# Cross-attention and routed FFN on one core: fewer weight parts in the attention loop, two slot tiles at least per expert, gate logits by quarter columns, first rows loaded first

## The chip, the cores and the metric

One core of one Trainium2 chip runs the whole kernel in one launch. The metric is the device time of one execution in microseconds (us); less is better. The timed runs and the profiled execution are separate executions.

## The reference

`x` is (16, 64, 512): 16 batches, 64 channels, 512 points; `ctx` is (16, 64, 128). Two layers, each behind a normalisation of the last axis and each added to `x`:

```python
q = einsum('oc,bcn->bon', Wq, ln(x)); k = einsum('oc,bcm->bom', Wk, ctx); v = einsum('oc,bcm->bom', Wv, ctx)
a = softmax(einsum('bcn,bcm->bnm', q, k) / sqrt(64), axis=-1)
x = x + einsum('oc,bcn->bon', Wskip, ln(x)) + einsum('bnm,bcm->bcn', a, v)

h = ln(x)                                   # 1024 rows of 512
logits = h @ W_gate + b_gate                # 8 experts
_, top = top_k(logits, 2)
y = relu(einsum('bsd,edh->bseh', h, W_e) + b_e)   # (.., 8, 512)
x = x + take_along_axis(y, top[..., None], axis=2).mean(axis=2)
```

Everything is float32. Only the two chosen experts of each of the 1024 rows have to be computed.

## The kernel before

The order of work is written out by hand: one instruction stream for each engine, tied by semaphores (`wait_ge`, `then_inc`). Streams run in order, so an instruction that waits holds all behind it on its engine.

**Attention, eight tiles.** A tile t is two batches, 128 partitions by 512 points. Setup folds Wq and Wk into one matrix (`at_twice`, L664), and turns Wv and Wskip on TensorE (L951, L952), from where VectorE copies them into place (`place_vs`, L666). Per tile: normalise (L581 on VectorE for tiles 0 and 1, L514 on ScalarE after), energies (L888), row maximum (L588, VectorE), exponentials (L488, ScalarE), normalised probabilities (L598, VectorE), their transpose (L907) and its copy (L497, ScalarE), skip product (L898), value product (L915), residual sum into `res` (L603, VectorE), statistics of the second normalisation (L608, L612), its root on GpSimd (L389, L391) and the normalised rows `xn2` (L402, GpSimd), which SyncE stores to HBM as `normed_rows` (L303), beside `res` itself as the first part of the output (L301).

**Gate.** `gate_turn` (L925) transposes `res` of a tile on TensorE, `gate_copy` (L472) brings it out of PSUM as `resT`, and `gate_logits` (L935) multiplies: for each of four chunks of 128 columns, `resT` is the stationary operand (128x128) and the centred gate weights (128x8) move; a float32 product is two instructions. VectorE scales the logits (L623) and takes the two best (L628, L632). In the loop, TensorE does `gate_logits(t - 1)` at the end of body t; the last three tiles come after the loop (L976 to L979). `resT` has two buffers.

**Split weights.** Expert weights are 32 parts of 128x512. Each is split into a high part, rounded by ScalarE (`split_hi`, L501, L507), and a rest by VectorE (`split_lo`, L681, L686). Constants say how many are made where: one high part in bodies 1 to 6 (`HI_TILES`), one low part in bodies 2 to 6 (`LO_BODIES`), 20 high parts during the routing (`HI_ROUTE`), then two high and three low parts a slot tile.

**Routing** (VectorE, L743 to L791). The choices of each expert are sorted into slots. An expert gets whole slot tiles of 128 rows, one at least. Choices that name the expert right after the token's other choice are marked `late` and filled in from the end of the expert's slots, the others from its start. A scan gives the slot, an integer conversion and a shift the tile in it (L771, L772), comparisons a one-hot matrix of the tile (`hi_eq`, times the token number in `hi_token`, L779) and of the place in it (`lo_hot`, L785), and TensorE's product of both (L998) the token of each slot: `gather_i` (L791).

**Experts, slot tile by slot tile.** GpSimd gathers 128 rows by an indirect DMA (L422, eight buffers), TensorE transposes them (L1008), ScalarE and VectorE split them (L543, L807), TensorE makes three products of four 512-column matmuls each (L1018), VectorE adds the bias (L815), ScalarE takes relu and half (L550), and GpSimd adds the tile to the output by an indirect DMA that accumulates (L437, `add_rows`). Scatter j waits until scatter j - 2 has landed; a flag `clash` per tile (loaded to a register at L453) makes it wait for j - 1 as well, where the first tile of an expert can hold late rows. There are 23 slot tiles in the program (`SLOT_TILES`); tiles from 16 on are under a register comparison (`if_used`, L279) with the number used. After the last tile each engine drains and meets the others in a barrier.

Idle products (`keep_busy`) fill TensorE's waits; the change leaves their numbers as they are.

## Time and profile before

| what | value |
|---|---|
| median of 3 timed runs | 155.61 us (155.61 to 156.51) |
| profiled execution, its own time | 154.19 us |
| its span, first to last instruction | 152.5 us |
| busy: TensorE, VectorE, ScalarE, GpSimd | 132.6, 105.5, 82.3, 90.6 us |
| slot tiles used (gathers, scatters) | 20, 20 |
| attention loop | about 12.8 to 58.7 us |
| gate of the last tiles and routing | 58.7 to 72.4 us |
| experts | 72.4 us to the end |

In the trace PE is TensorE's matmuls and PEld its weight loads, DVE VectorE, ACT ScalarE, POOL GpSimd, SP SyncE; a q behind a name (POOLq) is that engine's sequencer. "out<-in" names the tiles written and read, and "idle before <-" what ended the wait. An engine that reads full need not be the bound; what counts is what the last wait of a stage ends on. Times of single instructions overlap by their tails, so the cost of one in a row of its kind is best read from start to start.

### The profile page before, as it was taken

How to read it: one execution, taken by the hardware profiler on the slowest of the kernel's cores; microseconds unless marked ns; L12 is line 12 of the kernel's file. 1: busy time of each engine (PE TensorE's matmuls, PEld its weight loads, DVE VectorE, ACT ScalarE, POOL GpSimd, SP SyncE). 2: the span in 40 equal slices, each digit the busy share in tenths (PEclk: the TensorE clock that was granted, in tenths of full speed). 3: DMA queues.
4: the chain of work that ended last, by engine and by line, in shares of the span. 5: the costliest groups of instructions: out<-in, count | busy, mean ns of one | idle time of the engine just before them, and what ended most of it. 6: DMA issues, size and time to landing. Idle time of an engine off the chain costs nothing.

```text
span 152.5 us, 2939 instructions
## 1 busy us (share of the span) xinstructions
PE 132.6 (87%) x796; PEld 92.3 (61%) x796; DVE 105.5 (69%) x237; ACT 82.3 (54%) x236; POOL 90.6 (59%) x109
## 2 busy tenths in 40 slices
PE   6966999999999998996689999999999999999100
PEld 2334756646747636532268888888888888888000
DVE  0596998999999999899757999993445334442100
ACT  1359989998997983996015434342344222441100
POOL 7322449676637458500877788787887856455540
...
GB/s 84 270 374 354 387 388 384 387 393 259 142 74 64 140 130 113 274 246 142 94 182 193 151 139 140 142 149 164 163 184 164 155 156 110 77 81 121 80 73 56
DMA packets 14641, 28.12 MB, mean 184 GB/s; under 512 B 2337, under 2 KB 3361, under 8 KB 14497
## 3 DMA queue, kind: packets, MB, share of 16 engines
q0 software_dynamic: 4480, 10.49, 39.1%
...
q8 instruction: 8, 0.13, 0.3%
...
HBM read 18.49 MB, written 9.44 MB: 183 GB/s over the span
## 4 chain that ended last, share of the span: by engine, by line
PE 46%; DVE 21%; DMA 18%; issue 5%; ACT 3%; ACTq 1%; POOL 1%; POOLq 1%; DVEq 0%
PE energy L1018 24%; DMA out_dram<-ysb,scatter_i 13%; PE turned L1008 4%; PE energy L888 4%; DMA res<-in_x_dram 3%; DVE probs L598 3%; PE bank L898 3%; DVE negmax L588 3%; PE turned L907 2%; DMA xg<-normed_rows,gather_i 2%; PE bank L945 2%; DVE res L603 2%; PE bank L915 2%; DVE w_lo L686 2%; DVE stats L608 2%
## 5 line engine op out<-in xcount | busy, mean ns | idle before, releaser
L437 POOL DMA_INDIRECT out_dram<-ysb,scatter_i x20 | 32.0, 1602 | 15.0 <-ACT ysb L550 5.6
L543 ACT CAST xgT_hi<-turned 128x512 fp32r<-128x512 f32 x20 | 11.7, 587 | 35.7 <-PE turned L1008 35.7
L422 POOL DMA_INDIRECT xg<-normed_rows,gather_i x20 | 22.0, 1099 | 15.0 <-DVE gather_i L791 9.2
L815 DVE TENSOR_TENSOR ysb<-energy,b_rep 128x512 f32<-128x512 f32 x20 | 13.7, 687 | 20.5 <-PE energy L1018 20.5
L488 ACT ACTIVATE probs<-energy,negmax 128x128 f32<-128x128 f32 x64 | 22.8, 406 | 4.8 <-DVE negmax L588 4.8
L1018 PE MATMUL energy<-w_hi,xgT_hi 128*128 x80 | 23.3, 413 | 0.4 <-ACT xgT_hi L543 0.4
L1018 PE MATMUL energy<-w_hi,xgT_lo 128*128 x80 | 21.8, 394 | 0.0
L1018 PE MATMUL energy<-w_lo,xgT_hi 128*128 x80 | 21.7, 392 | 0.0
L686 DVE TENSOR_TENSOR w_lo<-w_raw,w_hi 128x512 fp32r<-128x512 f32 x32 | 21.0, 678 | 0.8 <-issue 0.8
L550 ACT ACTIVATE ysb<-ysb 128x512 f32<-128x512 f32 x20 | 12.6, 632 | 11.9 <-DVE ysb L815 11.9
L507 ACT CAST w_hi<-w_raw 128x512 fp32r<-128x512 f32 x32 | 18.3, 639 | 0.0
L402 POOL TENSOR_SCALAR xn<-res,mv,rstd 128x512 f32<-128x512 f32 x8 | 16.8, 2103 | 1.8 <-DMA normed_rows<-xn 1.2
L807 DVE TENSOR_TENSOR xgT_lo<-turned,xgT_hi 128x512 fp32r<-128x512 f32 x20 | 13.7, 686 | 5.1 <-ACT xgT_hi L543 5.1
L1018 PEld LDWEIGHTS energy<-w_lo,xgT_hi 128*128 128x128 f32 x80 | 15.0, 188 | 3.4
L1018 PEld LDWEIGHTS energy<-w_hi,xgT_lo 128*128 128x128 f32 x80 | 14.9, 188 | 3.4
L848 PE MATMUL turned<-idle_rows 128*128 128x512 f16 x58 | 15.9, 418 | 1.2 <-DVE idle_rows L567 1.2
L488 ACT ACTIVATION_READ_ACCUMULATOR probs<-energy,negmax 128x1 f32 x64 | 15.6, 245 | 0.0
L1018 PEld LDWEIGHTS energy<-w_hi,xgT_hi 128*128 128x128 f32 x80 | 13.6, 189 | 2.7 <-issue 0.9
L1008 PE MATMUL turned<-ident,xg 128*128 128x128 f32 x80 | 12.0, 272 | 1.4 <-DMA xg<-normed_rows,gather_i 1.4
L1008 PEld LDWEIGHTS turned<-ident,xg 128*128 128x128 f32 x80 | 9.9, 140 | 4.4 <-DMA xg<-normed_rows,gather_i 1.9
L598 DVE TENSOR_TENSOR probs<-probs,rinv 128x512 f32<-128x512 f32 x16 | 11.4, 751 | 0.3
L888 PE MATMUL energy<-kv,xn 64*128 64x128 f32 x128 | 9.3, 284 | 2.4 <-ACT probs L488 2.1
(122 smaller groups left out, 185.9 us busy)
## 6 DMA issues: line engine op xcount, KB each, us to landing
w_raw<-in_L_ffn_W_e_dram SPq DMA_DIRECT2D x8, 1024.0 KB, 12.8
...
```

Source lines behind the costliest of these rows:

```text
L402: pool.tensor_scalar(xn2[:, t % 2, :], res[:, t, :], mv2[:, t, 0:1], rstd2[:, t, 0:1], ALU.subtract, ALU.mult).then_inc(xn2_done, 1)
L422: pool.indirect_dma_start(xg[:, j % NX, :], None, rows2, bass.IndirectOffsetOnAxis(gather_i[:, j:j + 1], 0)).then_inc(gathered[j % NX], 16)
L437: pool.indirect_dma_start(out, bass.IndirectOffsetOnAxis(scatter_i[:, j:j + 1], 0), ysb[:, j % NG, :], None, bounds_check=TOKENS + P - 1, ...
L488: ins = act.activation(probs[:, t % 2, c, j, :], energy[:, j, c * M:(c + 1) * M], ACT.Exp, bias=negmax[:, t % 2, q:q + 1], accum_out=rowsu ...
L507: act.copy(w_hi[:, e, c, :], w_raw[:, e, c, :]).then_inc(hi_split, 1)
L598: v.tensor_tensor(rows, rows, rinv[:, t % 2, j * NCH:(j + 1) * NCH].rearrange("p (c a) -> p c a", a=1).to_broadcast([P, NCH, M]), ALU.mult ...
L686: v.tensor_tensor(w_lo[:, e, c, :], w_raw[:, e, c, :], w_hi[:, e, c, :].bitcast(F32), ALU.subtract).then_inc(lo_split, 1)
L807: v.tensor_tensor(xgT_lo[:, j % 2, :], turned[:, j % 2, :], xgT_hi[:, j % 2, :].bitcast(F32), ALU.subtract).then_inc(lo_turned, 1)
L848: pe.matmul(turned[:, 0, :] if scratch is None else scratch, rows[:, 0:P], rows, start=True, stop=True)
L888: mm = pe.matmul(energy[:, j, c * M:(c + 1) * M], xn[r, t % NXN, c * P:(c + 1) * P], kv[r, t // 2, t % 2, :], start=True, stop=True)
L1008: mm = pe.transpose(turned[:, j % 2, c * P:(c + 1) * P], xg[:, j % NX, c * P:(c + 1) * P], ident[:])
L1018: mm = pe.matmul(energy[:, j % 2, :], xp[:, j % 2, c * P:(c + 1) * P], wp[:, bass.ds(e, 1), c, :].rearrange("p b h -> p (b h)"), start=(st ...
```

## The change

- **First rows first.** The load of Wq goes from ScalarE's queue, ahead of the rows of tile 0, to SyncE's, between Wk and Wskip. `place_vs` goes from VectorE to ScalarE.
- **Weight parts.** In the loop one high and one low part in bodies 3 and 5 alone. After it 12 high parts, then the `hi_token` products, then 9 more; two high and two low parts a slot tile.
- **Gate by quarters.** The stationary operand is now the centred weights, 128x32 with 24 zero columns, and `resT` moves (128 columns). Chunk c writes its result to partitions 32c to 32c + 31 (`gate_parts`). The 128x128 result is copied out of PSUM (`parts_copy`, VectorE for tiles 0 to 5, ScalarE for 6 and 7), and one product with a 128x8 matrix `pick` sums the quarters and turns them (`gate_logits`), for tile t - 2 in body t. `resT` has three buffers.
- **Second normalisation** of tiles 5, 6 and 7 from GpSimd to ScalarE.
- **Routing.** `hi_up` by one float operation with a rounding constant in place of the two integer ones; `hi_token` as eight operations on ScalarE; `choose(0)` behind the residual of the last tile, and the weight part there is gone.
- **Slots.** Two slot tiles at least per expert, at most 28 in all (23 before), so an expert's weights are needed at tile 2e at the earliest, and the clash flag covers its second tile too.

ScalarE at the end of the attention loop; the names are those of the program (`resT` the transposed rows of the gate, `xn` here the second normalisation, `w_hi` a high part, `parts` the quarters). Before:

```order
L497 COPY probsT<-turned 128x512 [waits acc_ps,turned_ps] x2
L476 COPY resT<-bank 128x512 [waits logits_ps,resT_ps]
L507 CAST w_hi<-w_raw 128x512
L497 COPY probsT<-turned 128x512 [waits acc_ps,turned_ps] x2
L507 CAST w_hi<-w_raw 128x512 [waits w_loaded2]
L507 CAST w_hi<-w_raw 128x512
L476 COPY resT<-bank 128x512 [waits logits_ps,resT_ps]
L476 COPY resT<-energy 128x512 [waits logits_ps,resT_ps]
L507 CAST w_hi<-w_raw 128x512 x2
```

And now:

```order
L524 COPY probsT<-turned 128x512 [waits acc_ps,turned_ps] x2
L503 COPY resT<-bank 128x512 [waits parts_ps,resT_ps]
L524 COPY probsT<-turned 128x512 [waits acc_ps,turned_ps] x2
L503 COPY resT<-bank 128x512 [waits parts_ps,resT_ps]
L529 ACTIVATE xn<-res,shift,rstd 128x512 [waits rows2_out1,shift2_done]
L529 ACTIVATE xn<-res,shift,rstd 128x512 [waits rows2_out0,shift2_done]
L503 COPY resT<-energy 128x512 [waits parts_ps,resT_ps]
L535 COPY parts<-bank 128x128 [waits logits_ps,parts_ps]
L535 COPY parts<-energy 128x128 [waits logits_ps,parts_ps]
L529 ACTIVATE xn<-res,shift,rstd 128x512 [waits rows2_out1,shift2_done]
L545 CAST w_hi<-w_raw 128x512 [waits w_loaded1]
```

Two weight parts ahead of the copies of the last two tiles are gone, and two normalisations stand between these copies; two copies of parts and a third normalisation stand ahead of the weight parts.

TensorE from the value product of the last tile on (`turned`, `energy` and `bank` are PSUM). Before:

```order
L915 MATMUL bank<-probsT,kv 64x512 [waits turned_sb]
L932 MATMUL bank<-ident,res 128x128 [waits resT_sb,acc_used]
L932 MATMUL bank<-ident,res 128x128 x3
L932 MATMUL energy<-ident,res 128x128 [waits exp_done,acc_used]
L932 MATMUL energy<-ident,res 128x128 x3
L945 MATMUL bank<-w_centred,resT 128x8 [waits logits_used,resT_sb,gate_centred]
L945 MATMUL bank<-w_centred,resT 128x8 x3
L945 MATMUL bank<-w_centred,resT 128x8 [waits kv_sb,resT_sb,gate_centred]
L945 MATMUL bank<-w_centred,resT 128x8 x3
L945 MATMUL energy<-w_centred,resT 128x8 [waits exp_done,resT_sb,gate_centred]
L945 MATMUL energy<-w_centred,resT 128x8 x3
```

And now:

```order
L986 MATMUL bank<-ident,res 128x128 x3
L999 MATMUL bank<-resT,w_centred 32x128 [waits logits_used,resT_sb,gate_centred]
L999 MATMUL bank<-resT,w_centred 32x128 x3
L986 MATMUL energy<-ident,res 128x128 [waits exp_done,acc_used]
L986 MATMUL energy<-ident,res 128x128 x3
L999 MATMUL bank<-resT,w_centred 32x128 [waits kv_sb,resT_sb,gate_centred]
L999 MATMUL bank<-resT,w_centred 32x128 x3
L1005 MATMUL bank<-pick,parts 128x8 [waits parts_sb,pick_done] x2
L999 MATMUL energy<-resT,w_centred 32x128 [waits exp_done,resT_sb,gate_centred]
L999 MATMUL energy<-resT,w_centred 32x128 x3
L1005 MATMUL energy<-pick,parts 128x8 [waits parts_sb,pick_done]
```

The parts product of tile 5 now stands ahead of the last transpose, and the picks of tiles 5 and 6, which wait for copies on VectorE and ScalarE, stand ahead of the parts product of tile 7.

The diff, cut to its core:

```diff
@@ constants
-    SLOT_TILES = MIN_TILES + E - 1
+    LEAST = 2
+    SLOT_TILES = 2 * (C * B // P) + LEAST * (E - 2)
...
+    GW = P // NCH
+    NRT = 3
...
+        ROUND = 1.5 * 2 ** 23
+        MIDDLE = (P - 1) / 2
...
-        HI_START, HI_WAIT, HI_ROUTE, HI_EACH = 2, 2, 20, 2
-        HI_TILES = range(1, NT - 1)
-        LO_BODIES = range(2, NT - 1)
-        LO_EARLY, LO_EACH = 10, 3
+        HI_START, HI_ROUTE, HI_GATHER, HI_EACH = 2, 12, 9, 2
+        LO_BODIES = range(3, NT - 1, 2)
+        LO_EARLY, LO_FIRST, LO_EACH = 4, 3, 2
@@ SyncE and ScalarE, start
             load_twice(1, Wk, qk_loaded)
+            sp.dma_start(w_small[:, 0, 0, :], Wq).then_inc(qk_loaded, 16)
             load_twice(3, Wskip, vs_loaded)
...
-            act.dma_start(w_small[:, 0, 0, :], Wq).then_inc(qk_loaded, 16)
             act.dma_start(res[:, 0, :], x_t[0]).then_inc(x_loaded[0], 16)
@@ GpSimd
+                if t in ACT_NORM2:
+                    pool.wait_ge(rstd2_done, t + 1)
+                    pool.tensor_scalar(shift2[:, t, :], mv2[:, t, 0:1], rstd2[:, t, 0:1], -1.0, ALU.mult, ALU.mult).then_inc(shift2_done, 1)
...
-            pool.memset(steps128[:, 0:1], -1.0).then_inc(steps_done, 1)
+            pool.memset(steps128[:, 0:LEAST], -1.0).then_inc(steps_done, 1)
...
-                clashes.append(pool.value_load(clash_i[0:1, j:j + 1], min_val=0, max_val=1))
+                clashes.append(pool.value_load(clash_i[0:1, j:j + 1], min_val=0, max_val=1) if j else None)
@@ ScalarE
+            def norm2(t):
+                act.wait_ge(shift2_done, t - ACT_NORM2[0] + 1)
+                act.wait_ge(rows2_out[t % 2], 16 * (t // 2))
+                act.activation(xn2[:, t % 2, :], res[:, t, :], ACT.Identity, bias=shift2[:, t, 0:1],
+                               scale=rstd2[:, t, 0:1]).then_inc(xn2_late_done, 1)
+
+            def parts_copy(t):
+                act.wait_ge(parts_ps, t + 1)
+                act.wait_ge(logits_ps, t - 1)
+                act.copy(parts[:, t % 2, :], parts_of(t)).then_inc(parts_sb, 1)
...
-                if t == NT - 1:
-                    split_hi(HI_WAIT)
                 if t >= 1:
                     gate_copy(t - 1)
-                if t in HI_TILES:
+                if t in LO_BODIES:
                     split_hi(1)
+                if t - 2 in ACT_NORM2:
+                    norm2(t - 2)
+            norm2(NT - 2)
             gate_copy(NT - 1)
+            parts_copy(NT - 2)
+            parts_copy(NT - 1)
+            norm2(NT - 1)
             split_hi(HI_ROUTE)
+            for t in range(NT):
+                act.wait_ge(hi_eq_done, 1)
+                act.activation(hi_token[:]..., hi_eq[:]..., ACT.Copy, scale=token_no[:, t:t + 1]).then_inc(hi_token_done, 1)
+            split_hi(HI_GATHER)
@@ VectorE
+            v.tensor_reduce(pick[:], ident[:].rearrange("p (c w) -> p w c", w=GW)[:, 0:E, :], AX.X, ALU.add).then_inc(pick_done, 1)
...
+                if t >= 3:
+                    parts_copy(t - 3)
                 if after:
                     row_max(t + 1, 0)
...
-            decide(0)
+            parts_copy(NT - 3)
+            mark_late(0)
+            name_kind(0)
             residual(NT - 1)
             stats_2(NT - 1)
             mean_var2(NT - 1)
-            split_lo(1)
+            choose(0)
...
-            chain(v.tensor_copy(slot_i[:], slot_f[:]))
-            chain(v.tensor_scalar(hi_i[:], slot_i[:], 7, None, ALU.arith_shift_right))
+            chain(v.tensor_scalar(hi_up[:], slot_f[:], 1.0 / P, ROUND, ALU.mult, ALU.add))
...
+            chain(v.tensor_scalar(hi_off[:], hi_up[:], -ROUND, float(-P), ALU.add, ALU.mult))
...
-            v.tensor_copy(clash_i[:], clash_f[:]).then_inc(clash_done, 1)
+            v.tensor_tensor(clash_i[:, 1:ST], clash_f[:, 1:ST], clash_f[:, 0:ST - 1], ALU.max).then_inc(clash_done, 1)
@@ TensorE
                 for c in range(NCH):
-                    mm = pe.matmul(logits_of(t), resT[:, t % 2, c, :], w_centred[:, c, :], start=(c == 0), stop=(c == NCH - 1))
-                mm.then_inc(logits_ps, 1)
+                    mm = pe.matmul(parts_of(t)[c * GW:(c + 1) * GW, :], w_centred[:, c, :], resT[:, t % NRT, c, :], start=True, stop=True)
+                mm.then_inc(parts_ps, 1)
+
+            def gate_logits(t):
+                pe.wait_ge(pick_done, 1)
+                pe.wait_ge(parts_sb, t + 1)
+                pe.matmul(logits_of(t), parts[:, t % 2, :], pick[:], start=True, stop=True).then_inc(logits_ps, 1)
...
                 values(t)
+                if 2 <= t < NT - 1:
+                    gate_logits(t - 2)
```

## Rows read from the trace of the kernel before

**Rows 1.** Windows: length, busy us of PE, PEld, DVE, ACT, POOL; PEclk, DMA, GB/s.

```profile
12.80:37.10 24.30, 24.27 (x202) 15.93 (x204) 22.80 (x50) 23.38 (x87) 13.90 (x24) 1.00 1.04 376
37.10:58.70 21.60, 20.64 (x140) 11.72 (x140) 20.77 (x52) 18.49 (x67) 12.85 (x13) 1.00 0.27 102
...
85.50:122.20 36.70, 36.70 (x183) 30.23 (x183) 25.39 (x41) 13.46 (x23) 30.03 (x22) 1.00 0.85 154
```

**Rows 2.** Time line of GpSimd: start, duration, what, idle before it.

```profile
72.39 1.26 POOL L422 DMA_INDIRECT xg<-normed_rows,gather_i  x1 [9.23 <-DVE gather_i L791]
...
85.50 1.79 POOL L437 DMA_INDIRECT out_dram<-ysb,scatter_i  x1 [0.69 <-issue]
...
145.69 1.55 POOL L437 DMA_INDIRECT out_dram<-ysb,scatter_i  x1 [1.67 <-DMA out_dram<-ysb,scatter_i]
```

**Rows 3.** Chain of waits, its last part: start, duration, what.

```profile
145.47 0.29 POOLq L453
```

**Rows 4.** Single lines, sequencers: duration in ns min/median/max, first and last start in us.

```profile
L453 POOLq TENSOR_LOAD <-clash_i x23: 283/306/933, 77.3 to 146.9; - x23
...
L60 POOLq DRAIN  x1: 4641/4641/4641, 147.6 to 147.6; - x1
...
L337 SPq COMPARE_BRANCH  x5: 34/34/50, 139.0 to 150.6; - x5
```

**Rows 5.** Time lines of SyncE, ScalarE, TensorE and VectorE at the start.

```profile
2.33 0.61 SPq L309 DMA_DIRECT2D w_small<-in_L_xattn_Wv_dram  x1
...
1.39 0.60 ACTq L459 DMA_DIRECT2D res<-in_x_dram  x1
...
6.56 0.27 PE L951 MATMUL bank<-ident,w_small 64*128 64x64 f32 x1
...
8.78 1.28 DVE L588 TENSOR_REDUCE negmax<-energy 128x4 f32<-128x512 f32 x2
```

**Rows 6.** Time line of TensorE in bodies 4 and 5.

```profile
42.60 1.08 PE L915 MATMUL bank<-probsT,kv 128*64 128x512 f32 x4
...
46.36 0.96 PE L945 MATMUL bank<-w_centred,resT 128*128 128x8 f32 x8
47.25 1.16 PE L888 MATMUL energy<-kv,xn 64*128 64x128 f32 x16
```

**Rows 7.** Chain of waits, bodies 5 to 7.

```profile
42.93 1.28 DVE negmax L588 x2
...
46.38 0.59 DVE w_lo L686
...
48.68 1.28 DVE negmax L588 x2
...
54.49 0.69 DVE res L603
```

**Rows 8.** Groups by line and form: count, busy us, mean ns of one.

```profile
L679 DVE COPY kv<-bank 128x512 f32<-128x512 f32 x1 | 0.7, 681 | 0.0
...
L664 DVE TENSOR_SCALAR at_twice<-bank 128x64 f32<-128x64 f32 x1 | 0.2, 225 | 0.4 <-PE bank L854 0.4
```

**Rows 9.** Chain of waits, last logits and routing.

```profile
62.05 0.24 DVE logits L623
...
68.40 0.57 DVE hi_token L779 x2
68.97 2.41 DVE lo_hot L785 x4
```

**Rows 10.** Time line of ScalarE from body 4 to the routing.

```profile
41.66 0.88 ACT L514 ACTIVATE xn<-res,shift,rstd 128x512 f32<-128x512 f32 x1
42.38 0.64 ACT L476 COPY resT<-bank 128x512 f32<-128x512 f32 x1
...
58.11 0.59 ACT L476 COPY resT<-bank 128x512 f32<-128x512 f32 x1 [0.93 <-PE bank L932]
...
60.78 10.49 ACT L507 CAST w_hi<-w_raw 128x512 fp32r<-128x512 f32 x20
```

110 lines of the change are left out of this document (68 added, 42 removed).

## The prediction

> Terms: body t is iteration t of the attention loop; times on the time line are microseconds from the start of the profiled span.
>
> **What bounds the kernel now.** I read the windows first [rows 1]. From 12.8 to 37.1 TensorE is busy 24.27 of 24.30 us, with ScalarE 23.38 and VectorE 22.80 right behind: three engines share the limit. From 37.1 to 58.7 VectorE is busy 20.77 of 21.60 counted by busy time, and the chain shows it back to back. From 85.5 to 122.2 TensorE shows 36.70 of 36.70, which looks like the bound; but GpSimd shows 30.03 busy with gaps of only 0.3 us before each of its 22 transfers, so it is as full. The granted clock is 1.00 (the 2.4 GHz level) in all of these.
>
> Then the POOL time line [rows 2]: the first gather starts at 72.39, the first scatter at 85.50 (nine gathers are queued ahead of it), the last scatter at 145.69. Behind the last gather, from 122 on, each scatter waits until the scatter two before it has landed, some 4.8 us. So the second half is a chain on GpSimd that starts when the gather indices exist. An earlier index moves it as a whole; faster matrix work inside it does not. Moving the start by x moves the end by x.
>
> Last, what closes the span [rows 3, 4]. After the last scatter GpSimd's sequencer still walks over the unused slot tiles. The slot count is 23 and 20 tiles are used, so three loads of a clash flag follow (145.47, two more, the last at 146.9: 0.71 us per unused tile), then a DRAIN from 147.6 that takes 4.64 us, until 152.2. SyncE sees the last scatter landed at 150.6. The DRAIN ends 1.7 us behind that.
>
> **The change part by part.** *Start.* Moving the load of Wq off the ACT queue lets rows 0 issue at 0.80 instead of 1.39 [rows 5]: up to 0.6 us. But on the SP queue Wskip and Wv are now third and fourth; Wv, issued at 2.33, is issued some 0.65 later. Today TensorE transposes Wv and Wskip at 6.56, straight after they land, ahead of the first energies. Those transposes are late next: they come at 6.6 to 7.2 instead. VectorE loses the three copies of place_vs, which today hold the first row maximum until 8.78; it then waits for the energies alone, at some 8.4. ScalarE takes the copies while it is idle. Bounds: a gain of 0.6 (all of the issue) and a loss of 0.1 (Wv 0.65 late in full). I take -0.4.
>
> *Gate on TensorE.* Eight instructions took from 46.36 to 47.25, 0.89 us a tile [rows 6]. Now eight with 32 stationary columns and 128 moving ones, and two for the pick. The nearest row with few stationary columns is the value product, 512 columns, four instructions in 1.08 us, 0.27 each; a quarter of the columns gives 0.068, times eight 0.54, of which the last one's tail is no time of its own: 0.5 us. The pick is two instructions of the old kind, 0.22. Bounds for the eight: 0.2 (four column groups beside each other) and 0.89 (as before). In the TensorE-bound stretch body 1 has parts only: -0.39. Body 2 has parts and pick, -0.17; but VectorE, 22.80 busy of 24.30 [rows 1], gets a copy more to do from body 3 on, so I count -0.12. The Trainium skill (TensorEngine Tiling (Array Packing), Tiling Modes) says that four tiles of 128x32 work independently, so up to four times as fast. The value product is already split in two column groups, and its 0.27 us an instruction does not look halved: 512 columns at one a cycle of the 2.4 GHz level would be 0.21 us for one group alone (an estimate). By the rule the eight would be near 0.13 us, another 0.4 off the sum; I go by the row and keep the rule as part of a rival.
>
> *VectorE, bodies 4 to 6.* The chain [rows 7] gives 42.93 to 48.68 for body 5, 5.75 us, with one w_lo of 0.59. The weight part goes from bodies 2, 4 and 6 and stays in 3 and 5. Each body from 3 on gets a copy of 128x128 out of PSUM. No row has this size; 64 columns take 0.225 and 512 take 0.681 [rows 8], so 0.29 by a straight line; in chain 0.28. Bodies 4 and 6: -0.60 + 0.28 = -0.32 each; body 5: +0.28; together -0.36. TensorE, busy 20.64 of 21.60 there and relieved by 0.17 a body, leaves room for that and no more; for waits between engines so evenly loaded I add 0.1. Bound of the group: -0.9 (copy free, no friction) to +0.4.
>
> *End of attention.* Measured from N = 54.49, the start of body 7 on VectorE. Before, the last logits are read at 62.05, N + 7.56 [rows 9]. Now choose(0) moves behind the residual and a w_lo goes, but that is not what this waited for: it waited for TensorE's three logits products, and those for ScalarE. The new chain runs over ScalarE [rows 10]: the copy of tile 6 starts at N + 3.62 as before and occupies 0.47; behind it now stand two normalisations taken from GpSimd, each 0.72 by the start-to-start of 41.66 and 42.38, so the copy of tile 7 starts at N + 5.53 and ends near 6.1. Then parts of tile 6 copied (6.4), its pick and the parts product of tile 7 (7.1), ScalarE's copy (7.5), the pick (7.85): the last logits at N + 7.9, so +0.35.
>
> *Routing.* Two integer conversions of 16 elements become one operation (-0.21); the two hi_token products (0.57 [rows 9]) leave VectorE (they stand right ahead of lo_hot); hi_eq grows from 384 to 464 elements (+0.10); hi_off with its wait adds 0.2, and lo_h is no longer covered (+0.1). Sum -0.38. The hi_token work is on ScalarE behind 12 weight parts of 0.525 (20 in 10.49): free at about N + 14.6, half a microsecond after hi_eq. Eight small operations, even at 0.25 each, end at N + 16.6, before the last lo_hot at N + 16.8 (71.38 - 54.49 = 16.9 before). They are hidden by lo_hot; if that cover went, 0.2 to 0.5 us would show. The gate and routing end together is -0.03.
>
> *Weight parts later.* Four instead of eight low parts exist when the indices are made, and 25 instead of 30 high ones. Expert e is first needed at tile 2e at the earliest (two tiles at least per expert), and VectorE makes two parts a tile: eight before the first bias, 12 after tile 1, needed at tile 4. So they stay two tiles ahead, with one part a tile less than before: nothing.
>
> *Slots.* Adding up the choices of the reference for its inputs gives 257, 244, 229, 282, 256, 280, 241 and 259 rows per expert, so 3+2+2+3+2+3+2+3 = 20 tiles with a minimum of one or of two. Early choices are 196 or more everywhere, so no clash waits in either. But the slot count goes from 23 to 28: five more unused tiles at 0.71 us on GpSimd's sequencer after the last scatter, 3.5 us. The DRAIN then starts at 151.1 instead of 147.6, measured against the same chain. What covers the walk is the landing of the last scatter, at 150.6; it covers 3.0 of the 3.5. What the DRAIN then takes no row shows, since today it always starts before the landing. Lower bound 0: it ends 1.7 us after the landing anyway. Upper bound 3.5: it takes 4.64 from wherever it starts. I take the case that the 1.7 us behind the landing are work of the DRAIN itself and start at the later of the two: +0.5. The Trainium skill (DMA: Bandwidth & Descriptors, Latency and other measured facts) gives a tensor_load a floor of about 600 ns; here 23 of them have a median of 306 ns [rows 4]. By the page's figure an unused tile would cost some 1.0 us, and eight of them would end the walk near 153.5; the row decides.
>
> Skips of a gather ahead of tiles 12 to 19 stand before a wait for a landing or beside a 1.55 us issue: nothing.
>
> **Sum.** -0.4 - 0.39 - 0.12 - 0.36 + 0.1 - 0.03 = -1.2 until the first gather; nothing in the expert stage; +0.5 at the end: -0.7. Against the profiled execution, 154.19 us (span 152.5 and 1.7 around it), that is 153.5. The three timed runs have a median of 155.61, 1.4 higher; I carry the difference over: 154.9.
>
> **The rivals.**
> 1. *Faster:* the DRAIN's end hangs on the landing alone (for it: it ends after the landing today, and the walk fits into its present length), and the column groups do run beside each other. -1.2 - 0.4 = -1.6: 154.0. Chance 0.23.
> 2. *Slower:* the DRAIN's 4.64 us are a price from its own start. Then every unused tile is on the path: -1.2 + 3.5 = +2.3, 157.9. It decides as soon as more than none of the walk is uncovered, 0.7 us for each unused slot tile. Against it: 4.64 would be a long fixed price, and its end near a landing a coincidence. Chance 0.14.
> 3. *Nothing gained before the gathers:* TensorE, in order, now waits at each pick for a copy on VectorE that follows both normalisations, and the turn of the next probabilities stands behind it. Today TensorE's value product ends at 43.68 and VectorE is past the normalisations at 42.93 [rows 6, 7], so the copy of 0.28 fits into 0.7; but VectorE loses that lead where TensorE gets faster, and then some 0.2 us a body comes back. With +0.5 at the end: 156.0. Chance 0.13.
> Forecast: 0.5.
>
> **How the numbers follow.** A measurement of this kernel tells about 1%, 1.56 us, from no change. The forecast's own range is 153.9 to 156.0. Faster by over 1% (below 154.05): some 0.05 of the forecast's 0.5 and most of rival 1, 0.26. Slower (above 157.2): rival 2 and a little of 3, 0.17. The rest, 0.57, is within. The range 153.3 to 157.0 leaves out rival 2 and the far side of rival 1.
>
> **What would show it.** In the new profile: first rows issued at 0.80; the gate's eight in about 0.5 us a tile; bodies 4 and 6 near 5.4 and body 5 near 6.0 us on VectorE; the last logits 7.9 us behind the start of body 7; the first gather at about 71.2; 73.3 us from there to the last scatter, as before; 28 loads of the clash flag, the last near 149.2, and a DRAIN that ends near 151.6. The forecast is wrong if the first gather comes at 72 or later, if it comes before 70.5, or if the time from first gather to last scatter is not 73.3: then the expert stage isn't the rigid chain that I take it for.

## The result

The changed kernel takes 158.76 us (median of four runs, 158.34 to 159.56) against 155.61 for the kernel before: ratio 1.026, interval 1.021 to 1.032, so 3.15 us or 2.6% slower. The forecast was 154.9 us within 153.3 to 157.0, and both were wrong. Timed once more beside other kernels (e9 below) the two medians were 158.43 and 155.41, 1.9% apart. Medians here are of all timed runs, ratios of the fast ones alone (within 1.5% of the fastest run of their kernel). By ratios the slowdown is 2.6% in the first comparison and 1.0% (0.2 to 1.8%) in e9's: that the changed kernel is slower is shown twice, by how much is not settled between these.

Beside the experiments the kernel before was timed 67 times, from 153.5 to 159.3 us. The 15 of these with a mean granted clock of 0.975 or more have a median of 155.0 us, the 11 with 0.950 or less one of 157.2, so a good part of the spread goes with the clock. Its four medians, of 11 to 23 runs each, differ by 1.0 us; differences of medians below 1 us therefore tell little, and the stages of the profiles are what the reasons below rest on.

The profiled execution took 158.35 us with a span of 156.5 (before 154.19 and 152.5). Windows of it, columns as in [rows 1]; the first two and the last answer to those of before, the middle two are new:

```profile
12.80:37.10 24.30, 24.29 (x189) 14.86 (x191) 21.50 (x49) 21.51 (x83) 13.53 (x23) 0.93 1.05 382
37.10:58.70 21.60, 20.71 (x161) 10.81 (x160) 19.04 (x50) 17.02 (x64) 12.32 (x13) 1.00 0.21 80
12.80:17.00 4.20, 4.20 (x26) 2.95 (x28) 2.90 (x6) 3.27 (x12) 0.00 (x0) 0.59 1.09 370
64.00:67.00 3.00, 3.00 (x12) 1.36 (x13) 1.96 (x10) 3.00 (x7) 0.00 (x0) 0.53 0.87 270
87.99:124.70 36.71, 36.71 (x184) 30.25 (x183) 28.81 (x47) 15.37 (x28) 30.01 (x23) 1.00 0.84 156
```

The granted clock is 0.93 instead of 1.00 over 12.8 to 37.1. In its first 4.2 us it is 0.59: mostly the 1.2 GHz level. A second such stretch lies at 64 to 67. The kernel before had neither in its profile: 1.00 in both stretches.

Time line of TensorE (start, duration, engine and line, what, idle time ahead of it):

```profile
9.22 1.24 PE L902 MATMUL turned<-idle_rows 128*128 128x512 f16 x5
12.79 1.93 PE L942 MATMUL energy<-kv,xn 64*128 64x128 f32 x16 [2.33 <-ACT probs L515]
...
19.48 1.16 PE L942 MATMUL energy<-kv,xn 64*128 64x128 f32 x16
...
47.20 0.43 PE L999 MATMUL bank<-resT,w_centred 128*32 128x128 f32 x8
47.55 1.16 PE L942 MATMUL energy<-kv,xn 64*128 64x128 f32 x16
...
49.85 0.36 PE L1005 MATMUL bank<-pick,parts 128*128 128x8 f32 x2
...
59.16 0.42 PE L999 MATMUL bank<-resT,w_centred 128*32 128x128 f32 x8
60.96 0.66 PE L986 MATMUL energy<-ident,res 128*128 128x128 f32 x4 [1.38 <-DVE res L659]
...
63.75 0.36 PE L1005 MATMUL energy<-pick,parts 128*128 128x8 f32 x2 [0.48 <-ACT parts L535]
63.96 2.52 PE L902 MATMUL turned<-idle_rows 128*128 128x512 f16 x6
```

The second and the third energies in the kernel before:

```profile
12.82 1.16 PE L888 MATMUL energy<-kv,xn 64*128 64x128 f32 x16 [2.11 <-ACT probs L488]
...
17.96 1.16 PE L888 MATMUL energy<-kv,xn 64*128 64x128 f32 x16
```

In the changed kernel five idle products end near 10.5; then TensorE pauses 2.33 us for ScalarE (2.11 before), and behind the pause the 16 products of the second energies take 1.93 us where they take 1.16 at the upper level. The third energies start at 19.48 instead of 17.96. The gate's eight products on quarter columns take 0.35 us, start to start (47.20 to 47.55), against 0.89 before [rows 6]: 0.044 us an instruction.

Time line of VectorE, bodies 4 to 7 and the end of attention. The copies of L757 are the new parts copies:

```profile
38.11 0.28 DVE L757 COPY parts<-bank 128x128 f32<-128x128 f32 x1
...
43.48 0.28 DVE L757 COPY parts<-bank 128x128 f32<-128x128 f32 x1
...
49.42 0.28 DVE L757 COPY parts<-bank 128x128 f32<-128x128 f32 x1
...
54.78 0.28 DVE L757 COPY parts<-bank 128x128 f32<-128x128 f32 x1
55.42 0.69 DVE L659 TENSOR_TENSOR res<-bank,res 128x512 f32<-128x512 f32 x1 [0.36 <-PE bank L969]
...
59.66 0.29 DVE L757 COPY parts<-bank 128x128 f32<-128x128 f32 x1 [1.97 <-PE bank L999]
...
60.23 0.68 DVE L659 TENSOR_TENSOR res<-bank,res 128x512 f32<-128x512 f32 x1
...
64.14 0.23 DVE L679 SCALAR_TENSOR_TENSOR logits<-energy,rstd,bg_rep 128x8 f32<-128x8 f32 x1 [0.26 <-PE energy L1005]
...
67.05 0.42 DVE L806 TENSOR_TENSOR_SCAN incl<-scan_keep,bank 128x128 f32<-128x128 f32 x1 [0.77 <-PE bank L1052]
...
71.36 2.50 DVE L839 TENSOR_TENSOR lo_hot<-iota_h,lo_h 128x512 f16<-128x512 f16 x4
```

Bodies 4, 5 and 6, from one parts copy to the next, last 5.37, 5.94 and 5.36 us, where [rows 7] had 5.75 for body 5. But the residual of tile 6 comes at 55.42, later than the 54.49 of before, as the start was late. Then the row to see: the copy at 59.66 had VectorE idle for 1.97 us. It waits for the parts products of tile 5, which stand on TensorE behind the values of tile 7 and the turn of tile 6 (59.16 in the fence above). The residual of tile 7, whose sums were there at 58.65, is queued behind the copy and comes at 60.23. The last logits are read at 64.14 instead of 62.05 [rows 9].

Time lines of ScalarE and of GpSimd, which answer to [rows 10] and [rows 2]:

```profile
59.75 1.52 ACT L529 ACTIVATE xn<-res,shift,rstd 128x512 f32<-128x512 f32 x2
...
62.14 0.27 ACT L535 COPY parts<-bank 128x128 f32<-128x128 f32 x1
63.34 0.27 ACT L535 COPY parts<-energy 128x128 f32<-128x128 f32 x1 [0.93 <-PE energy L999]
...
64.22 6.32 ACT L545 CAST w_hi<-w_raw 128x512 fp32r<-128x512 f32 x12
71.07 1.98 ACT L591 ACTIVATE hi_token<-hi_eq,token_no 128x58 f16<-128x58 f16 x8 [0.53 <-DVE hi_eq L831]
```

```profile
74.87 1.26 POOL L450 DMA_INDIRECT xg<-normed_rows,gather_i  x1 [11.65 <-DVE gather_i L845]
...
87.99 1.74 POOL L465 DMA_INDIRECT out_dram<-ysb,scatter_i  x1 [1.29 <-ACT ysb L606]
...
146.88 1.55 POOL L465 DMA_INDIRECT out_dram<-ysb,scatter_i  x1 [1.58 <-DMA out_dram<-ysb,scatter_i]
```

And the sequencers' lines, which answer to [rows 4]: duration in ns min/median/max, first and last start:

```profile
L481 POOLq TENSOR_LOAD <-clash_i x27: 283/318/987, 88.2 to 152.2; - x27
```

```profile
L63 SPq DRAIN  x1: 7/7/7, 151.8 to 151.8; - x1
L63 POOLq DRAIN  x1: 3335/3335/3335, 153.0 to 153.0; - x1
```

First gather to last scatter is 72.01 us (before 73.30), last scatter to the end of the span 9.62 (before 6.81). GpSimd's DRAIN is shorter than before, 3.34 instead of 4.64 us, but it starts at 153.0 instead of 147.6: GpSimd was still walking over its eight unused slot tiles when the last scatter landed (SyncE's DRAIN, which waits for that landing, comes at 151.8).

### The profile page after: what moved, and what is told of

It is laid out like the page before. It is cut to its first block, busy times and chain, and to the rows that moved or that the text cites. A ratio compares the mean times of both kernels' runs of the same rounds, so it can differ in the third digit from the quotient of the medians.

```text
span 156.5 us, 3056 instructions
## 1 busy us (share of the span) xinstructions
PE 134.6 (86%) x812; PEld 90.2 (58%) x812; DVE 104.6 (67%) x239; ACT 87.2 (56%) x252; POOL 85.7 (55%) x111
## 4 chain that ended last, share of the span: by engine, by line
PE 45%; DMA 27%; issue 8%; DVE 6%; ACT 6%; POOLq 1%; POOL 1%; SPq 0%; DVEq 0%; ACTq 0%
DMA out_dram<-ysb,scatter_i 22%; PE energy L1084 11%; PE energy L942 6%; PE bank L969 5%; PE bank L952 5%; PE turned L961 4%; ACT probs L515 3%; PE turned L1074 2%; DMA w_small<-in_L_xattn_Wq_dram 2%; DMA xg<-normed_rows,gather_i 2%; PE bank L986 2%; PE bank L919 2%; PE turned L902 2%; DVE lo_hot L839 2%; PE bank L927 1%
## 5 line engine op out<-in xcount | busy, mean ns | idle before, releaser
L450 POOL DMA_INDIRECT xg<-normed_rows,gather_i x20 | 20.7, 1037 | 17.4 <-DVE gather_i L845 11.6
L734 DVE TENSOR_TENSOR w_lo<-w_raw,w_hi 128x512 fp32r<-128x512 f32 x32 | 21.6, 680 | 0.0
L902 PE MATMUL turned<-idle_rows 128*128 128x512 f16 x58 | 17.4, 450 | 1.2 <-DVE idle_rows L623 1.2
L545 ACT CAST w_hi<-w_raw 128x512 fp32r<-128x512 f32 x32 | 17.7, 622 | 0.0
L515 ACT ACTIVATION_READ_ACCUMULATOR probs<-energy,negmax 128x1 f32 x64 | 14.0, 218 | 0.0
L431 POOL TENSOR_SCALAR xn<-res,mv,rstd 128x512 f32<-128x512 f32 x5 | 12.3, 2452 | 0.6 <-DMA normed_rows<-xn 0.4
L942 PE MATMUL energy<-kv,xn 64*128 64x128 f32 x128 | 10.1, 301 | 2.6 <-ACT probs L515 2.3
L644 DVE TENSOR_REDUCE negmax<-energy 128x4 f32<-128x512 f32 x16 | 10.2, 681 | 2.4 <-PE energy L942 2.4
```

The lines of the kernel that those rows point to most:

```text
L450: pool.indirect_dma_start(xg[:, j % NX, :], None, rows2, bass.IndirectOffsetOnAxis(gather_i[:, j:j + 1], 0)).then_inc(gathered[j % NX], 16)
L515: ins = act.activation(probs[:, t % 2, c, j, :], energy[:, j, c * M:(c + 1) * M], ACT.Exp, bias=negmax[:, t % 2, q:q + 1], accum_out=rowsu ...
L545: act.copy(w_hi[:, e, c, :], w_raw[:, e, c, :]).then_inc(hi_split, 1)
L734: v.tensor_tensor(w_lo[:, e, c, :], w_raw[:, e, c, :], w_hi[:, e, c, :].bitcast(F32), ALU.subtract).then_inc(lo_split, 1)
L902: pe.matmul(turned[:, 0, :] if scratch is None else scratch, rows[:, 0:P], rows, start=True, stop=True)
L942: mm = pe.matmul(energy[:, j, c * M:(c + 1) * M], xn[r, t % NXN, c * P:(c + 1) * P], kv[r, t // 2, t % 2, :], start=True, stop=True)
```

## The experiments

All 15 runs are told with one table, in us, read from time lines as above. Its columns: start of the third energies on TensorE (L942); from there to the residual of tile 6 on VectorE (N); N to the last logits; these to the first gather; first gather to ScalarE's last pass over ysb; that pass to the last scatter; last scatter to the end of the span. An asterisk marks a stretch in which the granted clock was at its lower level for a part; the last two columns have none, as there TensorE's work ends and the clock falls in every profile.

| kernel | 3rd energies | to N | to logits | to gather | to last ysb | to scatter | to end | median | ratio to before |
|---|---|---|---|---|---|---|---|---|---|
| before | 17.96 | 36.52 | 7.57 | 10.34 | 70.11 | 3.19 | 6.81 | 155.61 | |
| changed | 19.48* | 35.94 | 8.72 | 10.73* | 70.07 | 1.94 | 9.62 | 158.76 | 1.026 (1.021-1.032) |
| e1 | 19.46* | 35.93 | 8.72 | 10.60* | 70.03 | 3.63 | 6.23 | 154.53 | 0.986 (0.979-0.994) |
| e2 | 17.48 | 35.91 | 8.72 | 10.80* | 70.05 | 1.84 | 9.70 | 157.86 | 1.016 (1.004-1.027) |
| e3 | 18.29 | 35.94 | 8.22 | 10.29* | 70.00 | 3.19 | 9.67 | 157.44 | 1.010 (1.003-1.016) |
| e4 | 18.86 | 36.52 | 7.57 | 10.90* | 69.98 | 2.61 | 10.36 | 158.66 | 1.028 (1.022-1.034) |
| e5 | 17.57 | 35.95 | 8.22 | 9.99 | 70.08 | 2.61 | 6.58 | 153.97 | 0.987 (0.983-0.991) |
| e6 | 19.03* | 35.93 | 8.80* | 10.93* | 70.00 | 2.44 | 6.67 | 154.56 | 0.989 (0.984-0.994) |
| e7 | 18.78 | 35.92 | 8.73 | 9.98 | 70.00 | 1.96 | 6.43 | 156.09 | 0.994 (0.988-1.000) |
| e8 | 19.48* | 36.89 | 9.04* | 10.93* | 69.93 | 3.33 | 6.70 | 157.90 | 1.005 (1.000-1.011) |
| e9 | 19.58* | 35.95 | 8.73 | 10.59* | 70.02 | 2.70 | 9.63 | 158.43 | 1.010 (1.002-1.018) |
| e10 | 17.38 | 36.42 | 7.26 | 10.15 | 69.98 | 4.01 | 6.30 | 153.75 | 0.992 (0.987-0.997) |
| e11 | 18.21 | 35.93 | 8.42* | 10.76* | 71.58* | 2.12 | 6.28 | 154.35 | 0.995 (0.990-0.999) |
| e12 | 18.34 | 35.93 | 8.22 | 9.98 | 70.15* | 3.01 | 6.47 | 153.92 | 0.989 (0.982-0.995) |
| e13 | 21.31* | 36.52 | 7.57 | 10.35 | 70.15 | 3.45 | 6.75 | 156.93 | 1.011 (1.003-1.018) |
| e14 | 19.76 | 35.92 | 7.48 | 10.20* | 70.04 | 2.19 | 6.61 | 153.94 | 0.988 (0.980-0.997) |
| e15 | 19.58* | 36.51 | 7.57 | 10.57* | 70.05 | 3.38 | 6.54 | 156.47 | 1.007 (1.001-1.012) |

The medians of the kernel before were 155.77 beside e1 to e4, 155.94 beside e5 to e8, 155.41 beside e9 to e12 and 156.42 beside e13 to e15. What the reader is to see first: where kernels have the same text for a stage, the stages of attention repeat to within some 0.05 us (third energies to N: 35.91 to 35.95 in eleven profiles) and the expert stage to 0.2, apart from the asterisks, the start (loads land when they will) and the wait of the last scatters for landings (1.84 to 4.01).

**The end (e4, e1, e6, e15).** Theory: GpSimd's walk over unused tiles ends the program. Rival: the end is something of the landings.

e4, the kernel before, walking further:
```
     ST = SLOT_TILES + 1
+    SLOT_TILES = 28
```
(on every engine; indices of the 24-wide tables are clipped for the tiles that are never used)

> The kernel before with every loop over slot tiles run to 28 instead of 23 and nothing else changed. Theory 1 (GpSimd's walk): last scatter to end 9.4 us instead of 6.54, time 2.9 us above the kernel before, 158.5 against 155.6. Rival (DRAIN of the kernel before had 2 to 3 us of slack that the walk fills): 0 to 1 us above. A DRAIN of a fixed 4.64 us from its own start would give 3.55 us.

e1, the changed kernel, walking less: the same line with 23.

> The changed kernel with every loop over slot tiles ended at 23 instead of 28; the tables stay 29 wide. Theory 1 (GpSimd's walk over the unused tiles ends the program): it walks over 3 unused tiles instead of 8 after its last scatter, its DRAIN starts about 3.5 us earlier (5 x 0.71) and is cut off by about 3.3 us at least behind that or by the last landing, so last scatter to end falls from 9.42 us to about the 6.54 us of the kernel before and the time by 2.9 us, to about 155.5. Rival (the last stretch grew because of the scatters, not the walk): last scatter to end stays at 9.0 us or more, the time falls by 0.5 us at most. First gather unchanged at 74.9 us in both.

e6, the changed kernel with 28 tiles, GpSimd alone leaving at once; e15 is the same edit to the kernel before:
```
-            for j in range(SLOT_TILES):
+            def tile(j):
...
+            def tiles_from(j):
+                with pool.If(used > j):
+                    tile(j)
+                    if j + 1 < SLOT_TILES:
+                        tiles_from(j + 1)
+            for j in range(MIN_TILES):
+                tile(j)
+            tiles_from(MIN_TILES)
```

> The changed kernel, 28 slot tiles kept, with GpSimd's tests nested, so that the first unused tile leads straight to the end and the clash flags of unused tiles are not loaded. Theory 1 (the walk alone made the end longer, and DRAIN then ends 1.67 us behind the last landing or 3.34 us behind its own start, whichever is later): last scatter to end about 6.5 us as in the kernel before (9.42 with the walk), DRAIN longer than 3.34 us again (4.5 us or more), time about 2.9 us under the changed kernel, 155.5 us, with the first gather where it was. Rival (DRAIN takes what it takes whenever it comes, or the long jump costs instruction loading of its own): last scatter to end 8 us or more.

> The kernel before with GpSimd's tests nested, so that it leaves at the first unused tile, nothing else. Theory 1 (its three unused tiles are hidden: DRAIN ends 1.67 us behind the last landing wherever it starts): DRAIN longer by as much as it starts earlier, about 6.1 us from 0.26 us behind the last scatter, last scatter to end 6.4 to 6.8 us as before, median within 0.7 us of the kernel before. Rival (each unused tile left out is worth 0.71 us): 2.1 us less.

Five tiles more made the kernel before 2.8% slower (158.66 against 155.77); five fewer took the changed one from 158.76 to 154.53; leaving the walk took it to 154.56; leaving it in the kernel before changed nothing (156.47 against 156.42). e4 and e1 shorten or lengthen the loops of all engines; e6 and e15 touch GpSimd's alone and say the same. The DRAIN lines of e4, of e1, of e6 and of e15 (SyncE's own DRAIN comes as soon as it has seen the last landing, so it dates that landing):

```profile
L61 SPq DRAIN  x1: 7/7/7, 151.0 to 151.0; - x1
L61 POOLq DRAIN  x1: 3335/3335/3335, 153.2 to 153.2; - x1
```

```profile
L64 POOLq DRAIN  x1: 3486/3486/3486, 150.9 to 150.9; - x1
L64 SPq DRAIN  x1: 7/7/7, 152.9 to 152.9; - x1
```

```profile
L63 POOLq DRAIN  x1: 6162/6162/6162, 147.4 to 147.4; - x1
L63 SPq DRAIN  x1: 7/7/7, 152.1 to 152.1; - x1
```

```profile
L60 POOLq DRAIN  x1: 6370/6370/6370, 147.6 to 147.6; - x1
L60 SPq DRAIN  x1: 7/7/7, 152.5 to 152.5; - x1
```

In e6 GpSimd's DRAIN starts at 147.4 and takes 6.16 us, until 153.5, 1.4 behind the last landing. In e15 it takes 6.37, until 154.0, 1.5 behind it; so did before's 4.64. In e4 and in the changed kernel, where all had landed before it began, it takes 3.335 us both times (e9 and e2 too). So it ends 1.4 to 1.5 us behind SyncE's sight of the landing, or 3.34 us behind its own start, whichever is later. Rival 2's fixed 4.64 us has fallen, and so has my 1.7.

One number looks like that rival's. In e4's profile the last scatter to the end is 10.36 us where 9.4 was expected. That is 3.55 us more than in the kernel before, just what five tiles at 0.71 us and a fixed DRAIN would give. But its DRAIN took 3.335 us; the walk was the longer part. Its eight loads of the flag start from 146.2 on and the DRAIN at 153.2, 0.88 us a tile, with one load of 0.89 us among them; in the changed kernel it is 0.78 (146.7 to 153.0), in the kernel before 0.71.

**The clock at the start (e2, e3, e7, e13).** e2:
```
-START_IDLE, PLACE_IDLE, VALS_IDLE, ... = 9, 1, 5, ...
+START_IDLE, PLACE_IDLE, VALS_IDLE, ... = 9, 1, 8, ...
```

> The changed kernel with 8 idle products instead of 5 ahead of the second energies. Theory 1 (TensorE's pause of 2.33 us there let the clock fall to its lower level for the 4 us that follow, and these sit on the path of the first attention bodies): the granted clock of 12.8 to 17 us is back at 1.00, the second energies take 1.16 us instead of 1.93, and the first gather comes 1.0 to 1.6 us earlier, about 73.5 us; time about 157.0. Rival (VectorE sets the pace of the loop and takes the loss back by body 5): clock back, but first gather earlier by 0.4 us at most, time 158.0 or more. Third way: clock still low, then the pause is not its cause.

e7, with loops to 23 and the old start:
```
-            sp.dma_start(w_small[:, 0, 0, :], Wq).then_inc(qk_loaded, 16)
+            act.dma_start(w_small[:, 0, 0, :], Wq).then_inc(qk_loaded, 16)
```
(first on ScalarE's queue again, and place_vs moved from ScalarE back to VectorE behind mean_var1(1))

> The changed kernel with loops ended at 23 and the start put back: Wq first on ScalarE's queue ahead of rows 0, and VectorE places Wv and Wskip. Theory 1 (the new start brought the clock down at 12.8 to 17 us): clock 1.00 there as in the kernel before, first gather 1.0 to 1.6 us earlier than the 74.71 us of the same kernel with the new start, time 153.0 to 153.5 against its 154.5. Rival (whether the clock falls there is settled in each execution anew and the start has no part in it): the median is within 0.7 us of 154.5. If the new start had gained its 0.4 us, the time would be 0.4 us longer, 154.9.

e13, the kernel before with `VALS_IDLE` 3:

> The kernel before with 3 idle products instead of 5 ahead of the second energies, nothing else. Theory 1 (a longer pause of TensorE there brings the clock down): pause 2.7 us instead of 2.11, granted clock of the 4 us behind it about 0.6, second energies to third 6.7 us against 5.16, first gather about 1.5 us later, 73.9 us, median 1.0 to 2.0 us above the kernel before. Rival (the pause only went together with it, the cause lies in the new start): clock 1.00 there, second energies to third 5.2 us, median within 0.5 us of before.

e2's profile has the third energies 2.0 us earlier and the first gather at 72.91, but its median is only 0.9 us below, within the spread, and the expected 157.0 was missed. In e13 the old start shows the drop, with its pause ahead of the second energies lengthened to 2.54 us (time line of TensorE, then the window behind it):

```profile
13.42 2.08 PE L888 MATMUL energy<-kv,xn 64*128 64x128 f32 x16 [2.54 <-ACT probs L488]
```

```profile
12.80:17.00 4.20, 3.58 (x22) 2.63 (x23) 2.78 (x5) 3.10 (x12) 0.36 (x2) 0.50 1.08 357
```

The second to the third energies took 7.9 us instead of 5.14, more than expected, since the clock stayed low until 19.4; the median rose by 0.5, less than expected. Over all 17 profiles a drop within 12.8 to 17 us came in 6 of 8 with a pause of 2.33 or 2.54 us, in 1 of 4 with 2.10 or 2.11 (e15, with the old start) and in none of 5 with 1.68 or less. So the longer pause of the new start goes with more drops, but the old start isn't free of them, and one profile a kernel does not show the pause to be the cause. e7's profile came out as theory 1 had it, the clock at 1.00 and the first gather 1.30 us earlier than e1's; its median is not below e1's (156.09, 154.53), and there theory 1 missed. In e7, as in e4, Wv landed late (TensorE waited some 0.5 us for it), and VectorE, which places Wv and Wskip there ahead of the first row maximum, held the first values and the row maximum back; the new start does not have that wait.

**The end of attention (e3, e10, e14) and the loop (e8).** e3 (ScalarE's next copy of parts also waits for the moved one):
```
-            parts_copy(NT - 3)
             mark_late(0)
             name_kind(0)
             residual(NT - 1)
             stats_2(NT - 1)
             mean_var2(NT - 1)
+            parts_copy(NT - 3)
```

> The changed kernel with VectorE's copy of the parts of tile 5 put behind the residual and statistics of tile 7 (ScalarE's next copy waits for it). Theory 1 (that copy waited for TensorE 1.97 us with the residual of tile 7 queued behind it): the residual of tile 7 starts about 1.5 us earlier (58.7 us), the last logits come at 62.6 us instead of 64.14 and, with TensorE's pause shorter, the clock of 64 to 67 us is back at 1.00, which gives another 0.4 to 0.8 us: first gather 72.5 to 73.3 us, time 156.1 to 156.9. Rival (another wait of the chain is late next, the logits of tile 5 or the copies of parts on ScalarE): last logits at 63.8 us or later, time 157.9 or more.

N to the last logits fell from 8.72 to 8.22 us, 0.5 of the 1.5 expected. The residual of tile 7 did come at N + 3.27 instead of 4.81, but the copy of the parts of tile 6 on ScalarE was late next, behind the two normalisations: the rival was right. The lines under e5 show that wait. The median of 157.44 is above the 156.1 to 156.9 expected, and the clock was low from 63.0 to 66.4 all the same. And in this run the third energies came late at the upper clock, since the gate's sum waited for the gate's bias vector to land:

```profile
17.30 1.06 PE L977 MATMUL bank<-w_gate,ones_f 128*128 128x8 f32 x8 [0.40 <-DMA bg_rep<-in_L_ffn_b_gate_dram]
```

e10, loops to 23 and the gate as before:
```
-                    mm = pe.matmul(parts_of(t)[c * GW:(c + 1) * GW, :], w_centred[:, c, :], resT[:, t % NRT, c, :], start=True, stop=True)
+                    mm = pe.matmul(logits_of(t), resT[:, t % NRT, c, :], w_centred[:, c, 0:E], start=(c == 0), stop=(c == NCH - 1))
```
(no pick, no parts copies on VectorE or ScalarE)

> The changed kernel with loops ended at 23 and the gate's logits made as in the kernel before (four products 128x8 accumulated, no copy of parts, no pick), all else of the change kept. Theory 1 (the quarter columns cost VectorE a copy in each body and a wait at the end, and what they save on TensorE is off the path; by the run with the parts in all bodies they cost 0.36 us in the loop): from the third energies to residual 6 35.4 to 35.8 us against 35.93 with quarter columns, from residual 6 to the last index 7.9 to 8.3 us against 9.26; together 1.1 to 1.9 us gained, median 152.8 to 153.6 against 154.53. Rival (TensorE sets the pace of bodies 4 to 6 once the weight parts are gone, so that the longer products come back into it): third energies to residual 6 36.2 us or more, and the two cancel: median 154.0 to 154.8.

```profile
45.69 0.96 PE L993 MATMUL bank<-w_centred,resT 128*128 128x8 f32 x8
46.57 1.16 PE L936 MATMUL energy<-kv,xn 64*128 64x128 f32 x16
...
58.09 1.85 PE L993 MATMUL bank<-w_centred,resT 128*128 128x8 f32 x16
59.99 1.03 PE L993 MATMUL energy<-w_centred,resT 128*128 128x8 f32 x8
```

```profile
53.80 0.69 DVE L658 TENSOR_TENSOR res<-bank,res 128x512 f32<-128x512 f32 x1 [0.56 <-PE bank L963]
...
61.06 0.23 DVE L678 SCALAR_TENSOR_TENSOR logits<-energy,rstd,bg_rep 128x8 f32<-128x8 f32 x1 [0.39 <-PE energy L993]
```

This is TensorE of e10, with 0.88 us for the eight (45.69 to 46.57) and 24 products in a row at the end, with no copy between them; and VectorE, from the residual of tile 6 to the last logits. That stretch, N to the last logits, is 7.26 instead of 8.72: the quarter columns cost 1.46 us behind the loop. In the loop they gain 0.49 (36.42 against 35.93): there the rival was right, and my theory that they cost 0.36 fell. Net, they lose 1.0 us.

e14 takes each form where it was better (quarter columns for tiles 0 to 4), with 28 tiles, the walk left at once and 8 idle products:

> The changed kernel, 28 slot tiles kept, with quarter columns for tiles 0 to 4 (made inside the loop) and the form of the kernel before for tiles 5 to 7 (made behind it), 8 idle products ahead of the second energies, GpSimd leaving its walk at once. Theory 1 (stage lengths add): third energies to residual 6 35.93 us, from there to the last index 7.80, from there to first gather 9.44 to 9.61 at full clock, first gather 70.7 to 71.1 us, median 152.0 to 153.2, 1.5 to 2.3% below the kernel before. Rival (the 7.80 us of the whole form came with a later residual 6, and ScalarE or GpSimd is late next): residual 6 to the last index 8.2 us or more.

35.92 and 7.48: the loop's gain is kept in full, and of the 1.46 us behind it 1.24 (the last index came 8.02 us behind N where 7.80 was expected). The stages add. It is 1.2% faster than before. Its start was odd: the first energies took 2.08 us instead of 1.16 while the clock's row says 1.00, which I can't explain.

e8, loops to 23 and the weight parts back in the loop:
```
-        HI_START, HI_ROUTE, HI_GATHER, HI_EACH = 2, 12, 9, 2
-        LO_BODIES = range(3, NT - 1, 2)
+        HI_START, HI_ROUTE, HI_GATHER, HI_EACH = 2, 12, 5, 2
+        LO_BODIES = range(2, NT - 1)
+        HI_TILES = range(1, NT - 1)
```
(ScalarE's high parts follow `HI_TILES` in place of `LO_BODIES`)

> The changed kernel with loops ended at 23 and the weight parts again in the bodies of the kernel before: high parts on ScalarE in bodies 1 to 6 instead of two, low parts on VectorE in bodies 2 to 6 instead of 3 and 5, the later ones fewer by as many. Theory 1 (VectorE sets the pace of bodies 4 to 6 and each low part there is on the path): residual 6 starts 0.3 to 0.9 us later than without (55.39 us less the start's clock) and the time is 0.3 to 0.9 us above the 154.5 of the kernel with two parts. Rival (ScalarE or TensorE sets the pace, or the gate on quarter columns made room): 0 to 0.2 us. Expert stage as ever 70.0 us from first gather to last relu.

The loop grew by 0.96 us, 0.32 for each of the three low parts of 0.59 if the four high parts on ScalarE cost nothing there, which no run separates. The end of attention grew by 0.32, with the lower clock in a part of it. The median grew by 3.4 us, more than the stages' 1.3, beyond what I can place. Theory 1 holds in its direction, a little above its upper end.

**Together (e5, e11, e12, and e9).**

> The changed kernel with the three edits of the first runs together: loops over slot tiles ended at 23, 8 idle products ahead of the second energies, the copy of the parts of tile 5 behind the residual of tile 7. Theory 1 (the three places where the changed kernel lost time are separate): first gather at 71.2 to 72.0 us, last relu 70.0 us behind it as in every run so far, end 9.5 to 10 us behind that: 151.0 to 152.5 us, 1.5% or more below the kernel before. Rival (the lower clock turns up in each execution somewhere, wherever one pause is filled): 154 us or more, with the granted clock below 0.8 in some 3 us ahead of the first gather.

```profile
12.43 1.16 PE L944 MATMUL energy<-kv,xn 64*128 64x128 f32 x16 [1.68 <-ACT probs L516]
...
60.15 0.36 PE L1007 MATMUL bank<-pick,parts 128*128 128x8 f32 x2 [1.03 <-ACT parts L537]
```

TensorE of e5: the pause ahead of the second energies is 1.68 us, and the pick of tile 6 waits 1.03 us for ScalarE. First gather 71.73 as expected, span 151.0, but a median of 153.97, above the expected 152.5: its seven timings had mean clocks of 0.953 to 0.980, so others of them may have had the drop after all; only the first was profiled.

> The changed kernel itself once more, beside the others of this call, for its spread. Theory 1 (the clock's drop at 12.8 to 17 us comes in most executions with the new start and 5 idle products: 4 profiles of 5 so far, against 0 of 5 with the old start or 8 idle products): median 158 to 159.5, second energies to third 6.7 us with the drop, 5.2 to 5.8 without; from the third energies to residual 6 35.9 us, from there to the last index 9.26 us, from last scatter to end 9.4 us, in each case as in its first profile. Rival: one of these three stretches moves by more than 0.3 us between executions, and the sum by stages of the first profile is worth less.

It came out so: 6.70, 35.95, 8.73 and 9.63 us, the same stages as in the first profile.

> The changed kernel, 28 slot tiles kept, with GpSimd leaving its walk at once, 8 idle products ahead of the second energies and the copy of the parts of tile 5 behind the residual of tile 7. Theory 1: as the run with the three edits (first gather 71.7 us at full clock, 153.97 us median), DRAIN hanging on the last landing: 153.3 to 154.3 us. Rival (the copy or the idle products bring other waits in this combination): above 155.

> The same with five idle products more in TensorE's pauses at the end of attention: two ahead of the turn of the residual of tile 7, one ahead of the logits of tile 6, two ahead of those of tile 7. Theory 1 (these pauses, 1.03 and 0.48 us among them, let the clock fall ahead of the counts): no drop at 60 to 67 us in the profile, last index to first gather 9.44 us, median 0.2 to 0.5 us below the kernel without them and a narrower spread. Rival (the idle products stand in the way of the turn and the logits): residual 6 to the last index 9.0 us or more against 8.77, median not below. Third way: clock still drops there, then those pauses are not what decides it.

e11 154.35 and e12 153.92: both below the kernel before. e11 had a drop at 62 us and another at 79 (its expert stage is the one that took 71.58 us). e12, which filled the pauses ahead of 62 us, had none there, but one at 72 to 75; its runs spread over 2.7 us where e11's spread over 1.6, not narrower as expected. e5, without filling, had no drop at either place, and e14 had one at 64 behind a pause of 0.21 us. What decides the second drop stays open.

## Why the prediction was wrong

Step by step, at the upper clock unless said:

- *Start, -0.4.* Third energies at 17.38 to 17.57 in three profiles of the new start, 17.96 before: -0.4 to -0.6. Right, but only where loads landed early and the clock stayed up: three more of the new start at the upper clock have 18.21 to 18.34, and the other two of the old start 18.78 and 18.86. That TensorE's pause would grow from 2.11 to 2.33 us, and that a drop of the clock could follow which costs some 2 us, I had not looked for. In the profiled execution the start is +1.52.
- *Gate on TensorE, -0.39 and -0.12.* Third to fourth to fifth to sixth start of the energies: 5.79, 5.59, 6.57 before, 5.79, 5.15, 6.46 after: -0.44 and -0.11. Near enough, but by two misses that partly cancel: the eight took 0.35 us and not 0.5, 0.54 less than before, and the four transposes ahead of them, start to start, 0.59 instead of 0.50. The Trainium skill (TensorEngine Tiling (Array Packing), Tiling Modes) says that four 128x32 tiles work independently. The trace agrees with the rule in part: 0.35 us for the eight is faster than my straight line (0.5) and slower than the 0.13 of my estimate from the rule.
- *VectorE, bodies 4 to 6, -0.36 + 0.1.* The three bodies were put at 5.4, 6.0 and 5.4 and came at 5.37, 5.94 and 5.36. The step still failed at its border: N is the residual, and ahead of it stand one more copy (54.78) and 0.36 us for the values of tile 6. From 37.18 to N was 17.30 us, from 38.11 to N is 17.31: 0.0 instead of -0.26. Rival 3's wait of TensorE for that copy is small here: the copy at 49.42 ends at 49.70, the values at 49.73, and the pick starts at 49.85.
- *End of attention, +0.35.* +1.15. I had no wait ahead of the copy of the parts of tile 5; it waits for products that TensorE reaches only after the values of tile 7 and the turn of tile 6, and holds the residual of tile 7 back. With that wait gone, e3 and e5 still have 8.22: the copy of the parts of tile 6 stands on ScalarE behind the two normalisations and the copy of tile 7's rows, and the pick waits 1.03 us for it. I did count these, but at N + 7.9. The normalisations alone are not the cost: e10 has them on ScalarE too and reads the last logits at N + 7.26. e10 gives the sum of both, 1.46 us.
- *Routing, -0.38.* 10.34 to 9.98 or 9.99 us in e5, e7 and e12: -0.36. Right, though e10, also at the upper clock, has 10.15. With the lower clock it is 10.2 to 10.9, in either kernel.
- *Expert stage, rigid.* First gather to the last pass over ysb is 69.93 to 70.15 us in all but one of 17 profiles. Rigid up to there (the odd one, e11, had the lower clock for 3 us of it), so the weight parts made later cost nothing, as forecast; but I had put the last scatter into it, and that waits for earlier landings, 1.84 to 4.01 us. My stated test of 73.3 us was on the wrong instruction.
- *End, +0.5.* +2.81 in the profile, +2.9 in e4's medians: most of the miss. The walk was 5.4 us in my sum and is 6.08 (last scatter at 146.88, DRAIN at 152.96), and the DRAIN's own least length was taken as 1.7 and is 3.34. The step that failed is "the 1.7 us behind the landing are work of the DRAIN itself". Rival 2 had the direction, and of all the forecasts its 157.9 came nearest, but by luck: it put the end at +3.5 with a DRAIN fixed at 4.64 us, and kept the -1.2 ahead of the gathers that did not come. I gave it 0.14. The Trainium skill (DMA: Bandwidth & Descriptors, Latency and other measured facts) puts a tensor_load at no less than about 600 ns. The trace does not agree: 27 here have a median of 318 ns, and an unused tile takes 0.78 us in all.

One stated sign of being wrong was a first gather at 72 or later; it came at 74.87, for the start and the end of attention. At the upper clock the stages before the gather add to -0.4 - 0.58 + 1.15 - 0.36 = -0.2 instead of -1.2, and the end to +2.8: +2.6. The rest of the measured 3.15 is within what the medians can tell. The clock at the start does not explain the slowdown: e1, with the same new start and the same drops but without the walk, is faster than the kernel before. Left out of this sum is the stretch from the last pass over ysb to the last scatter, which is 1.84 to 4.01 us over the 17 profiles; no run was made to show what sets it. For the profiled pair the sum closes: +1.52 - 0.58 + 1.15 + 0.39 - 0.04 - 1.25 + 2.81 = +4.0.
